# A hypergraph block on one core: blocks of other kinds on TensorE joined, low parts and weights moved between engines, a new prologue

## The chip, the cores and the metric

The kernel runs on one core of one Trainium2 chip. The metric is the device time of one execution in microseconds, here the median of three runs. Beside it stands one profiled execution, from which all rows come; its span is measured from its first to its last instruction. TensorE (PE) multiplies, VectorE (DVE), ScalarE (ACT) and GpSimd (POOL) do the elementwise work, and SyncE (SP) starts the transfers. SBUF holds tensors, PSUM takes TensorE's output, in banks of 512 fp32 columns.

## What is computed

For each of 128 graphs with 128 nodes of 256 features:

```python
H = (adj != 0)                    # incidence, 128x128
w = adj[first row]                # weight of each edge
Dn = 1 / (H @ w);  Be = 1 / H.sum(axis=0)
conv(x, W, b) = Dn * (H @ (Be * (H^T @ (x @ W^T)))) + b
h = layer_norm(relu(conv(x, W1, b1)), gamma, beta)      # 512 wide
y = conv(h, W2, b2)
out = layer_norm(x + (y + x))     # 256 wide, no scale or shift
```

Everything is fp32. The kernel keeps that precision by splitting an operand into a high part in fp32r and a low part (the rest), and adding three products: high by high, high by low, low by high.

## The kernel before

**Tiling.** Four graphs make a group (G4 = 4), so 32 groups. A group is 512 node columns. `over_groups` runs groups 0 and 1 by hand, 2 to 27 in a loop of pairs, and 28 to 31 by hand; `iteration(k, off)` is the work of one step, for group g = 2k + off. Each engine has its own order of calls, written out by hand, and every operation waits on semaphores for what it needs; an engine executes in order, so a waiting instruction holds all that is queued behind it.

**A step on TensorE.** `sums` of group g+2 (counts of the incidence and weighted sums: eight bf16 products with 3 columns), four `hidden` products of group g (24 fp32r products with 512 columns), with `square_incidence` of group g+1 (fp32, four products that show as 8 passes) between the second and the third, `mix` of group g-1 (twelve fp32r products with 256 columns, in two halves), `make_u` of g+1 in two blocks (fp32, 8 passes each), `second` of group g (48 fp32r products with 256 or 258 columns) for the four node blocks b, `turn_incidence` of group g+3 (four bf16 transposes) inside the first of these, and `turn_squares` (four fp32 transposes of `sq_all`) before the last. The fp32 and bf16 blocks are the ones "of other kinds".

**A step on the other engines.**
- ScalarE (L486 to L540): `h_block` (relu of a hidden bank into h_sb), `h_high` (h_hi), `v_high`, `square` (h_sq), `copy_inc_t_bf` and `copy_inc_t`, `u_high`, `at_high`, and last `normalise` of group g-1 (four activations into out_sb), which waits for z_shift.
- VectorE (L636 to L740): `h_variance` of g-1 from column 256 of ps_v and q_sum, `inverses` (reads the sums out of PSUM, then reciprocals), `incidence`, `v_rows`, `scale_at` (at_sb), `h_low` (h_lo, two operations of 1024 columns), `z_rows`, `z_moments`, `z_variances`, `u_low`, `sum_squares` (q_sum, reads the turned squares), `z_shifts`.
- GpSimd (L339 to L401): `h_scale` (h_rstd, a power), `edge_columns` (group_w), `weigh_edges` (edge_inc), `residual` in halves (xb_sb), `low_v` in halves (v_lo), `add_pair` twice (sq_pair), `add_squares` (sq_all), `z_scale` (z_var, then the power z_rstd), `low_at` (at_lo).
- SyncE: loads adj (four groups ahead), stores the output, sends d_inv through DRAM to spread it over the partitions, and loads x.

**Banks.** `ps_v` has four banks, `hid0` and `hid1` one each (hidden, then u), `ps_y` takes mix, and `ps_adj` takes in turn the turned incidence, the sums, the squared incidence and the turned squares. So the order of these four in a group is fixed by who has read the bank: `square_incidence` of g+1 waits for `sums_read`, and `sums` waits for `q_summed`:

```python
wait(pe, q_summed, g - 2)                    # in sums
wait(pe, sums_read, g + 2)                   # in square_incidence
wait(pe, inc_t_ready, g + 4)                 # in turn_squares
```

**Start.** Before group 0, TensorE runs products on the identity (`stay_warm`), turns the incidence and the first weights, `turn_w1` in two halves, spreads d_inv by transposes (`spread_d`), and makes u. In `first_iteration` the second weights are scaled by gamma (GpSimd), centred (`centre_w2`, VectorE) and turned (`turn_w2`), and beta's part is spread (`spread_t`, `keep_t`).

## Time and profile before

| | us |
|---|---|
| median of 3 runs | 563.72 (563.66 to 563.75) |
| the profiled execution | 565.05 |
| its span | 562.9 |
| TensorE busy | 546.0 (97%) |
| GpSimd busy | 493.3 (88%) |
| VectorE busy | 460.6 (82%) |
| ScalarE busy | 390.2 (69%) |
| DMA, mean of 16 engines | 31.8% |

Busy time of an engine is the union of its instructions' times. TensorE's products overlap: the time from one start to the next is what one costs in a stream, and the duration beside it is longer. In the timelines an entry with x8 holds eight instructions of one line in a row, and the bracket at its end tells for how long its engine was idle before it and what ended that. A wait that is shorter than about 0.1 us gets no bracket.

### The profile page before, as it was taken

How to read it: one execution, taken by the hardware profiler on the slowest of the kernel's cores; microseconds unless marked ns; L12 is line 12 of the kernel's file. 1: busy time of each engine (PE TensorE's matmuls, PEld its weight loads, DVE VectorE, ACT ScalarE, POOL GpSimd, SP SyncE). 2: the span in 40 equal slices, each digit the busy share in tenths (PEclk: the TensorE clock that was granted, in tenths of full speed). 3: DMA queues.
4: the chain of work that ended last, by engine and by line, in shares of the span. 5: the costliest groups of instructions: out<-in, count | busy, mean ns of one | idle time of the engine just before them, and what ended most of it. 6: DMA issues, size and time to landing. Idle time of an engine off the chain costs nothing. (4 is left out here: it accounts for less than half of the span.)

```text
span 562.9 us, 13325 instructions
## 1 busy us (share of the span) xinstructions
PE 546.0 (97%) x4016; PEld 498.7 (89%) x4016; DVE 460.6 (82%) x987; ACT 390.2 (69%) x612; POOL 493.3 (88%) x434
## 2 busy tenths in 40 slices
PE   8899999999999999999999999999999999999983
PEld 7789999899999999999999999999999999999962
DVE  3978888888888888888888888888888888887865
ACT  4756678677668776667877766877676777676661
POOL 3689999999999999999999999999999999998862
PEclk9999999999999999999999999999999999999997
DMA  8133244233234322333323323423323332232112
GB/s 250 45 77 109 81 114 112 57 101 103 75 112 112 84 84 93 95 91 112 105 63 102 104 75 112 112 69 83 109 88 99 112 92 76 76 94 58 39 37 75
DMA packets 60744, 51.85 MB, mean 92 GB/s; under 512 B 6452, under 2 KB 56376, under 8 KB 60728
## 3 DMA queue, kind: packets, MB, share of 16 engines
q1 hardware_dynamic: 60728, 51.65, 31.8%
q8 instruction: 8, 0.13, 0.1%
q14 instruction: 8, 0.07, 0.0%
HBM read 34.80 MB, written 16.84 MB: 92 GB/s over the span
## 5 line engine op out<-in xcount | busy, mean ns | idle before, releaser
L1012 PE MATMUL ps_v<-w_hi,h_hi 128*128 128x258 f32 x512 | 141.2, 298 | 0.3 <-ACT h_hi L494 0.3
L536 ACT ACTIVATE out_sb<-z_sb,z_shift,z_rstd 128x256 f32<-128x256 f32 x124 | 64.5, 590 | 103.6 <-DVE z_shift L740 103.6
L1012 PE MATMUL ps_v<-w_lo,h_hi 128*128 128x256 f32 x512 | 133.2, 282 | 0.0
L376 POOL TENSOR_TENSOR sq_pair<-h_sq 128x512 f32<-128x512 f32 x64 | 109.6, 1731 | 9.3 <-ACT h_sq L499 8.9
L677 DVE TENSOR_TENSOR h_lo<-h_sb,h_hi 128x1024 fp32r<-128x1024 f32 x64 | 110.4, 1725 | 4.2 <-ACT h_hi L494 1.8
L360 POOL TENSOR_TENSOR v_lo<-v_sb,v_hi 128x512 fp32r<-128x512 f32 x61 | 106.8, 1770 | 1.3 <-ACT v_hi L523 1.3
L976 PE MATMUL hid<-u_hi,w_hi 128*128 128x512 f32 x256 | 107.0, 418 | 0.4 <-ACT h_sb L486 0.4
L1012 PE MATMUL ps_v<-w_hi,h_lo 128*128 128x258 f32 x512 | 105.9, 288 | 0.5 <-DVE h_lo L677 0.5
L976 PE MATMUL hid<-u_hi,w_lo 128*128 128x512 f32 x256 | 100.9, 394 | 0.0
L1012 PEld LDWEIGHTS ps_v<-w_hi,h_hi 128*128 128x128 f32 x512 | 97.5, 190 | 0.8 <-ACT h_hi L494 0.5
L1012 PEld LDWEIGHTS ps_v<-w_lo,h_hi 128*128 128x128 f32 x512 | 96.9, 189 | 0.0
L486 ACT ACTIVATE h_sb<-hid,b_col 128x512 f32<-128x512 f32 x128 | 85.0, 679 | 16.1 <-PE hid L976 16.0
L339 POOL TENSOR_TENSOR xb_sb<-x_sb,b_half 128x512 f32<-128x512 f32 x64 | 82.8, 1295 | 0.0
L976 PE MATMUL hid<-u_lo,w_hi 128*128 128x512 f32 x256 | 80.6, 396 | 0.0
L1012 PEld LDWEIGHTS ps_v<-w_hi,h_lo 128*128 128x128 f32 x512 | 78.7, 189 | 0.7 <-DVE h_lo L677 0.7
L494 ACT ACTIVATE h_hi<-h_sb 128x1024 fp32r<-128x1024 f32 x64 | 67.4, 1053 | 1.0
L391 POOL TENSOR_TENSOR h_rstd<-h_var,minus_half 128x4 f32<-128x4 f32 (+1 forms) x33 | 37.9, 1150 | 34.3 <-DVE h_var L700 34.3
L719 DVE SCALAR_TENSOR_TENSOR z_sb<-xb_sb,ps_y 128x512 f32<-128x512 f32 x64 | 44.0, 688 | 27.8 <-PE ps_y L1032 26.2
L950 PE MATMUL hid<-at_sb,x_sb 128*128 128x128 f32 x496 | 65.4, 275 | 0.3 <-DVE at_sb L665 0.3
L499 ACT ACTIVATE h_sq<-h_sb 128x1024 f32<-128x1024 f32 x64 | 63.9, 1043 | 0.0
L950 PEld LDWEIGHTS hid<-at_sb,x_sb 128*128 128x128 f32 x496 | 60.8, 192 | 0.5 <-DVE at_sb L665 0.5
L711 DVE SCALAR_TENSOR_TENSOR v_sb<-ps_v,h_rstd,t_all 128x256 f32<-128x256 f32 x128 | 53.2, 477 | 7.3 <-POOL h_rstd L391 6.2
(132 smaller groups left out, 1078.3 us busy)
## 6 DMA issues: line engine op xcount, KB each, us to landing
x_sb<-in_x SPq DMA_DIRECT2D x32, 512.0 KB, 3.6
out<-out_sb SPq DMA_DIRECT2D x31, 512.0 KB, 3.4
adj_sb<-in_adj SPq DMA_DIRECT2D x32, 256.0 KB, 3.7
d_inv_all<-d_inv_rows SPq DMA_DIRECT2D x30, 256.0 KB, 3.6
w_rows<-in_L_gnn_W SPq DMA_DIRECT2D x2, 512.0 KB, 5.2
out<-out_sb SPq DMA_DIRECT2D x2, 256.0 KB, 2.1
d_inv_rows<-d_inv SPq DMA_DIRECT2D x30, 2.0 KB, 3.4
gamma_all<-in_L_gnn_gamma SPq DMA_DIRECT2D x1, 256.0 KB, 8.0
```

The source lines that it names most:

```text
L339: nc.gpsimd.tensor_tensor(xb_sb[:, p, 2 * q:2 * q + 2], x_sb[:, p, 2 * q:2 * q + 2], b2_half[:, :, :], ALU.add).then_inc(xb_ready, 1)
L360: nc.gpsimd.tensor_tensor(v_lo[:, rows], v_sb[:, rows], v_hi[:, rows].bitcast(F32), ALU.subtract).then_inc(v_lo_ready, 1)
L376: nc.gpsimd.tensor_tensor(sq_pair[:, i], h_sq[:, 2 * i], h_sq[:, 2 * i + 1], ALU.add).then_inc(pair_ready, 1)
L486: nc.scalar.activation(h_sb[:, hb], ps_hid[hb % 2][:, :], ACT.Relu, bias=b1_col[:, hb:hb + 1]).then_inc(h_ready, 1)
L494: nc.scalar.activation(h_hi[:, two], h_sb[:, two], ACT.Copy).then_inc(h_hi_ready, 1)
L499: nc.scalar.activation(h_sq[:, two], h_sb[:, two], ACT.Square).then_inc(sq_ready, 1)
L536: nc.scalar.activation(out_sb[:, p, b], z_sb[:, b], ACT.Identity, scale=z_rstd[:, b:b + 1], bias=z_shift[:, b:b + 1]).then_inc(out_ready, 1)
L677: nc.vector.tensor_tensor(h_lo[:, two], h_sb[:, two], h_hi[:, two].bitcast(F32), ALU.subtract).then_inc(h_lo_ready, 1)
L711: nc.vector.scalar_tensor_tensor(v_sb[:, b], ps_v[:, b, 0:d_in], h_rstd[:, b:b + 1], t_all[:, :], ALU.mult, ALU.add).then_inc(v_ready, 1)
L950: last = nc.tensor.matmul(u_bank(k, off, db)[:, j * P:(j + 1) * P], x_sb[:, p, j, db * P:(db + 1) * P], at_sb[:, p, j], start=True, stop=True)
L976: last = nc.tensor.matmul(acc[:, :], w[:, db, cols], u[:, db], start=(i == 0), stop=(i == len(terms) - 1))
L1012: last = nc.tensor.matmul(ps_v[:, b, 0:n], h[:, hb, nodes_b], w[:, hb, 0:n], start=(piece == 0 and i == 0), stop=(piece == 2 and i == 1))
```

## The change

TensorE: `square_incidence(g+1)` moves to the head of the step, directly before `sums(g+2)`; the two `make_u` come together, directly before `turn_incidence(g+3)`, all ahead of `second`. `turn_squares` keeps its place before the last `second`. The sums go to bank ps_y (ps_adj for group 0) and wait there for `z_rows` of the group before; `square_incidence` now waits for `q_summed`. The turned squares of group 0 go to the last 128 columns of the four ps_v banks.

VectorE: `sum_squares` of g-1 opens the step (it closed the one before); `h_variance` is split in `h_means` and `h_variances`, through the sum in PSUM times -1/512^2 times itself; `read_sums` is apart from `inverses`, later in the step; `scale_at` comes before `v_rows`; `low_v` is done here, in place of GpSimd; `u_low` and the z operations interleave otherwise.

GpSimd: loses `low_v` and `weigh_edges`; `residual` of the first half comes before `h_scale`; `edge_columns` stands between `z_scale` and `low_at`; beta's product waits for the centring.

ScalarE: takes `weigh_edges`, as four activations with a scale per partition; `normalise` of g-2 opens the step; the incidence copies stand between the two `u_high`.

Start: two of four identity products are gone, `sums(0, 0)` comes before `turn_w1`, the second half of `turn_w1` behind `square_incidence(0, 0)`, `turn_incidence(0, 1)` between the two `make_u`, and `sums(0, 1)` behind the first hidden product.

```diff
-        def adj_bank(k, off):
+        def turned_inc(k, off):
...
-        def turned_bank(k, off):
-            return ps_y if isinstance(k, int) and grp(k, off) == 0 else ps_adj
+        def sums_bank(k, off):
+            return ps_adj if isinstance(k, int) and grp(k, off) == 0 else ps_y
+        def turned_squares(k, off):
+            if isinstance(k, int) and grp(k, off) == 0:
+                return ps_v[:, :, 512 - P:512]
+            return ps_adj[:, :].rearrange("p (j i) -> p j i", i=P)
         def u_bank(k, off, db):
...
+            pool.wait_ge(w2_centring, 2 + DB)
...
                 if last:
                     last_iteration(k, off)
                     return
+                residual(k, off, 0)
                 h_scale(k, off - 1, (0, 1))
-                if exists(k, off + 3):
-                    edge_columns(k, off + 3)
-                if exists(k, off + 2):
-                    weigh_edges(k, off + 2)
-                residual(k, off, 0)
-                low_v(k, off - 1, 0)
-                low_v(k, off - 1, 1)
                 residual(k, off, 1)
                 add_pair(k, off, 0)
                 add_pair(k, off, 1)
                 add_squares(k, off)
                 z_scale(k, off - 1, (0, 1))
-                if not last:
-                    low_at(k, off + 1)
+                if exists(k, off + 3):
+                    edge_columns(k, off + 3)
+                low_at(k, off + 1)
...
+            def weigh_edges(k, off):
+                g, p = grp(k, off), off % 2
+                wait(act, inv_ready, g + 1)
+                wait(act, inc_t_ready, g + 1)
+                wait(act, s_done, g - 1)
+                for j in range(G4):
+                    last = nc.scalar.activation(edge_inc[:, p, j], inc_t[:, p, j], ACT.Copy, scale=inv[:, j:j + 1])
+                last.then_inc(edge_inc_ready, 1)
             def normalise(k, off):
...
-                square(k, off, 0)
...
+                square(k, off, 0)
...
-                at_high(k, off)
+                weigh_edges(k, off + 2)
...
+                at_high(k, off)
...
             def last_iteration(k, off):
+                normalise(k, off - 2)
...
+                if not (isinstance(k, int) and grp(k, off) < 2):
+                    normalise(k, off - 2)
                 h_block(k, off, 0)
                 h_block(k, off, 1)
                 v_high(k, off - 1, 0)
                 h_high(k, off, 0)
+                h_block(k, off, 2)
                 v_high(k, off - 1, 1)
-                h_block(k, off, 2)
                 h_block(k, off, 3)
                 h_high(k, off, 1)
                 square(k, off, 0)
                 square(k, off, 1)
+                u_high(k, off + 1, 0)
                 if exists(k, off + 3):
                     copy_inc_t_bf(k, off + 3)
-                for db in range(DB):
-                    u_high(k, off + 1, db)
-                if exists(k, off + 3):
                     copy_inc_t(k, off + 3)
-                if not last:
-                    at_high(k, off + 1)
-                normalise(k, off - 1)
+                u_high(k, off + 1, 1)
+                if exists(k, off + 2):
+                    weigh_edges(k, off + 2)
+                at_high(k, off + 1)
...
+            def read_sums(k, off):
+                g = grp(k, off)
+                wait(dve, sums_done, g + 1)
+                wait(dve, d_inv_ready, g)
+                nc.vector.tensor_reduce(sums8[:, :], sums_bank(k, off)[:, 0:6 * G4].rearrange("p (j w) -> p j w", w=3),
+                                        AX.X, ALU.add).then_inc(sums_read, 1)
             def inverses(k, off):
...
-                wait(dve, sums_done, g + 1)
-                nc.vector.tensor_reduce(sums8[:, :], adj_bank(k, off)[:, 0:6 * G4].rearrange("p (j w) -> p j w", w=3),
-                                        AX.X, ALU.add).then_inc(sums_read, 1)
...
             def sum_squares(k, off):
...
-                nc.vector.tensor_reduce(q_sum[:, :], turned_bank(k, off)[:, :].rearrange("p (j i) -> p j i", i=P),
-                                        AX.X, ALU.add).then_inc(q_summed, 1)
-            def h_variance(k, off, halves):
+                nc.vector.tensor_reduce(q_sum[:, :], turned_squares(k, off), AX.X, ALU.add).then_inc(q_summed, 1)
+            def h_means(k, off, halves):
...
-                nc.vector.tensor_scalar(h_mean[:, cols], ps_v[:, cols, d_in], 1.0 / d_hid, None, ALU.mult
+                if isinstance(k, int) and g == 0:
+                    dve.wait_ge(sq_turned, 1)
+                nc.vector.tensor_scalar(h_mean[:, cols], ps_v[:, cols, d_in], -1.0 / (d_hid * d_hid), None, ALU.mult
...
-                nc.vector.scalar_tensor_tensor(mean_sq[:, cols], h_mean[:, cols], -1.0, h_mean[:, cols],
-                                               ALU.mult, ALU.mult).then_inc(mean_sq_ready, n)
+                nc.vector.tensor_tensor(mean_sq[:, cols], ps_v[:, cols, d_in], h_mean[:, cols], ALU.mult
+                                        ).then_inc(mean_sq_ready, n)
+            def h_variances(k, off, halves):
+                g, cols, n = grp(k, off), slice(2 * halves[0], 2 * halves[-1] + 2), len(halves)
+                done = 2 * g + halves[-1] + 1
...
+            read_sums(0, 0)
...
+            scale_at(0, 0)
...
-            scale_at(0, 0)
...
+                scale_at(k, off + 1)
...
-                sum_squares(k, off)
-            def low_v_half(k, off):
-                n = 2 * grp(k, off) + 1
-                dve.wait_ge(v_hi_ready, n + 1)
-                dve.wait_ge(y_done, 2 * n - 2)
-                nc.vector.tensor_tensor(v_lo[:, 2:4], v_sb[:, 2:4], v_hi[:, 2:4].bitcast(F32), ALU.subtract
-                                        ).then_inc(v_lo_half_ready, 1)
+            def low_v(k, off, q):
...
-                h_variance(k, off - 1, (0, 1))
+                sum_squares(k, off - 1)
+                h_means(k, off - 1, (0, 1))
+                h_variances(k, off - 1, (0, 1))
...
-                low_v_half(k, off - 1)
+                low_v(k, off - 1, 0)
+                low_v(k, off - 1, 1)
...
-                h_variance(k, off - 1, (0, 1))
+                sum_squares(k, off - 1)
+                h_means(k, off - 1, (0, 1))
+                h_variances(k, off - 1, (0, 1))
+                if exists(k, off + 3):
+                    incidence(k, off + 3)
+                scale_at(k, off + 1)
+                v_rows(k, off - 1, 0)
+                if exists(k, off + 2):
+                    read_sums(k, off + 2)
+                v_rows(k, off - 1, 1)
                 if exists(k, off + 2):
                     inverses(k, off + 2)
-                if exists(k, off + 3):
-                    incidence(k, off + 3)
-                v_rows(k, off - 1, 0)
-                v_rows(k, off - 1, 1)
-                if not last:
-                    scale_at(k, off + 1)
+                low_v(k, off - 1, 0)
                 h_low(k, off, 0)
                 z_rows(k, off - 1, 0)
+                low_v(k, off - 1, 1)
+                h_low(k, off, 1)
                 z_moments(k, off - 1, 0)
-                h_low(k, off, 1)
                 z_rows(k, off - 1, 1)
+                u_low(k, off + 1, 0)
                 z_moments(k, off - 1, 1)
                 z_variances(k, off - 1, 0)
                 z_variances(k, off - 1, 1)
-                if not last:
-                    u_low(k, off + 1, 0)
-                    u_low(k, off + 1, 1)
-                sum_squares(k, off)
+                u_low(k, off + 1, 1)
                 z_shifts(k, off - 1)
             over_groups(dve, iteration)
             v_rows(PAIRS - 1, 1, 0)
-            h_variance(PAIRS - 1, 1, (1,))
+            h_means(PAIRS - 1, 1, (1,))
+            h_variances(PAIRS - 1, 1, (1,))
             z_rows(PAIRS - 1, 1, 0)
             v_rows(PAIRS - 1, 1, 1)
             z_moments(PAIRS - 1, 1, 0)
...
             def turn_incidence(k, off):
...
-                wait(pe, at_ready, g - 1)
-                if isinstance(k, int) and g == 2:
-                    pe.wait_ge(u_lo_ready, 2)
+                if isinstance(k, int) and g in (2, 3):
+                    pe.wait_ge(at_ready, 2)
+                    wait(pe, inc_t_ready, g)
+                else:
+                    wait(pe, at_ready, g - 1)
...
-                    last = nc.tensor.transpose(adj_bank(k, off)[:, j * 64:(j + 1) * 64].bitcast(BF16), inc_bf[:, j],
+                    last = nc.tensor.transpose(turned_inc(k, off)[:, j * 64:(j + 1) * 64].bitcast(BF16), inc_bf[:, j],
...
             def sums(k, off):
-                g, bank = grp(k, off), adj_bank(k, off)
+                g, bank = grp(k, off), sums_bank(k, off)
...
-                if not (isinstance(k, int) and g == 3):
-                    wait(pe, q_summed, g - 2)
+                if isinstance(k, int) and g == 3:
+                    pe.wait_ge(t_ready, 1)
+                elif isinstance(k, int) and g == 2:
+                    pe.wait_ge(sums_read, 2)
+                elif not (isinstance(k, int) and g < 2):
+                    wait(pe, z_ready, 2 * (g - 3))
...
             def square_incidence(k, off):
-                g, p, bank = grp(k, off), off % 2, adj_bank(k, off)
+                g, p = grp(k, off), off % 2
...
-                if isinstance(k, int) and g < 2:
-                    pe.wait_ge(sums_read, g + 1)
-                elif exists(k, off + 1):
-                    wait(pe, sums_read, g + 2)
+                if isinstance(k, int) and g == 0:
+                    pe.wait_ge(sums_read, 1)
+                elif isinstance(k, int) and g == 1:
+                    pe.wait_ge(u_lo_ready, 2)
...
+                    if exists(k, off + 1):
+                        wait(pe, inc_t_ready, g + 2)
...
-                    last = nc.tensor.matmul(bank[:, j * P:(j + 1) * P], inc_t[:, p, j], edge_inc[:, p, j],
+                    last = nc.tensor.matmul(ps_adj[:, j * P:(j + 1) * P], inc_t[:, p, j], edge_inc[:, p, j],
...
             def turn_squares(k, off):
...
-                if isinstance(k, int) and g == 0:
-                    pe.wait_ge(t_ready, 1)
-                elif exists(k, off + 3):
+                first = isinstance(k, int) and g == 0
+                if exists(k, off + 3) and not first:
...
-                elif exists(k, off + 1):
-                    wait(pe, at_ready, g + 2)
-                else:
+                elif not exists(k, off + 3):
+                    wait(pe, at_ready, min(g + 2, GROUPS))
...
+                turned = turned_squares(k, off)
...
-                    last = nc.tensor.transpose(turned_bank(k, off)[:, j * P:(j + 1) * P], sq_all[:, j * P:(j + 1) * P], ident[:, :])
+                    last = nc.tensor.transpose(turned[:, j], sq_all[:, j * P:(j + 1) * P], ident[:, :])
...
             def second(k, off, b, pieces=(0, 1, 2)):
...
-                        if piece != 1:
-                            wait(pe, h_lo_ready, 2 * g + (piece + 2) // 2)
...
+                        if b == 0 and h is h_lo and hb % 2 == 0:
+                            wait(pe, h_lo_ready, 2 * g + hb // 2 + 1)
...
-                    if isinstance(k, int) and g == 0:
-                        pe.wait_ge(q_summed, 1)
+                    if b == 0 and exists(k, off + 3):
+                        wait(pe, sums_read, g + 4)
...
-                        if isinstance(k, int) and g == GROUPS - 2 and q == 1:
-                            pe.wait_ge(v_lo_half_ready, 1)
-                        else:
-                            wait(pe, v_lo_ready, 2 * g + q + 1)
+                        wait(pe, v_lo_ready, 2 * g + q + 1)
...
-            stay_warm(4)
+            stay_warm(2)
+            sums(0, 0)
...
-            sums(0, 0)
-            turn_w1(1)
...
-            turn_incidence(0, 1)
+            turn_w1(1)
...
             nc.tensor.transpose(ps_hid[0][:, 0:HB], b1_rows[:, :], ident[0:HB, 0:HB]).then_inc(b1_turned, 1)
             make_u(0, 0, 0)
+            turn_incidence(0, 1)
             make_u(0, 0, 1)
-            sums(0, 1)
             def first_iteration(k, off):
                 pe.wait_ge(w1_lo_ready, DB)
                 pe.wait_ge(b1_ready, 1)
                 hidden(k, off, 0)
+                sums(k, off + 1)
                 hidden(k, off, 1)
                 spread_d(k, off + 1)
...
-                turn_incidence(k, off + 2)
...
+                turn_incidence(k, off + 2)
...
+                sums(k, off + 2)
...
-                sums(k, off + 2)
...
-                pe.wait_ge(sums_read, 3)
...
                 if last:
                     last_iteration(k, off)
                     return
+                square_incidence(k, off + 1)
                 if exists(k, off + 2):
                     sums(k, off + 2)
-                hidden(k, off, 0)
-                hidden(k, off, 1)
-                if not last:
-                    square_incidence(k, off + 1)
-                hidden(k, off, 2)
-                hidden(k, off, 3)
+                for hb in range(HB):
+                    hidden(k, off, hb)
                 mix(k, off - 1, 0)
                 mix(k, off - 1, 1)
-                if not last:
-                    make_u(k, off + 1, 0)
+                make_u(k, off + 1, 0)
+                make_u(k, off + 1, 1)
+                if exists(k, off + 3):
+                    turn_incidence(k, off + 3)
                 second(k, off, 0, (0,))
-                if not last:
-                    make_u(k, off + 1, 1)
-                second(k, off, 0, (1,))
                 mix(k, off - 1, 2)
                 mix(k, off - 1, 3)
-                if exists(k, off + 3):
-                    turn_incidence(k, off + 3)
-                second(k, off, 0, (2,))
+                second(k, off, 0, (1, 2))
                 second(k, off, 1)
                 second(k, off, 2)
                 turn_squares(k, off)
```

## Rows read from the trace of the kernel before

**Rows 1.** The page: busy time by engine; groups by line with idle time before.
```profile
PE 546.0 (97%) x4016; PEld 498.7 (89%) x4016; DVE 460.6 (82%) x987; ACT 390.2 (69%) x612; POOL 493.3 (88%) x434
...
L536 ACT ACTIVATE out_sb<-z_sb,z_shift,z_rstd 128x256 f32<-128x256 f32 x124 | 64.5, 590 | 103.6 <-DVE z_shift L740 103.6
```

**Rows 2.** Busy time by stretch: PE, PEld, DVE, ACT, POOL, clock, DMA share, GB/s.
```profile
50.00:520.00 470.00, 469.60 (x3491) 431.65 (x3490) 395.68 (x845) 340.03 (x534) 433.27 (x366) 1.00 0.32 92
520.00:562.90 42.90, 31.41 (x198) 26.63 (x196) 29.10 (x70) 20.51 (x32) 26.29 (x26) 0.90 0.15 50
```

**Rows 3.** TensorE's timeline, around two turnings: start, duration, what.
```profile
282.17 0.40 PE L1012 MATMUL ps_v<-w_hi,h_lo 128*128 128x258 f32 x2
282.50 0.66 PE L992 MATMUL ps_adj<-ident,sq_all 128*128 128x128 f32 x4
...
283.12 0.28 PE L1012 MATMUL ps_v<-w_lo,h_hi 128*128 128x256 f32 x1
...
299.19 0.66 PE L992 MATMUL ps_adj<-ident,sq_all 128*128 128x128 f32 x4
```

**Rows 4.** GpSimd's timeline, one steady group.
```profile
270.39 0.21 POOL L345 COPY group_w<-edge_parts 128x12 bf16 x1
...
277.60 3.46 POOL L376 TENSOR_TENSOR sq_pair<-h_sq 128x512 f32<-128x512 f32 x2
281.14 1.31 POOL L385 TENSOR_TENSOR sq_all<-sq_pair 128x512 f32<-128x512 f32 x1
...
283.74 1.28 POOL L352 TENSOR_TENSOR at_lo<-at_sb,at_hi 128x512 fp32r<-128x512 f32 x1
```

**Rows 5.** TensorE's timeline, around blocks of other kinds, groups 0 and 15.
```profile
34.12 0.24 PE L924 MATMUL ps_adj<-count_w,inc_bf 128*128 128x3 bf16 x4
...
34.64 0.40 PE L976 MATMUL hid<-u_hi,w_lo 128*128 128x512 f32 x1
...
275.31 1.05 PE L950 MATMUL hid<-at_sb,x_sb 128*128 128x128 f32 x8
...
276.33 0.28 PE L1012 MATMUL ps_v<-w_lo,h_hi 128*128 128x256 f32 x1
...
284.44 0.26 PE L924 MATMUL ps_adj<-count_w,inc_bf 128*128 128x3 bf16 x4
...
284.98 0.40 PE L976 MATMUL hid<-u_hi,w_lo 128*128 128x512 f32 x1
```

**Rows 6.** VectorE's timeline, one steady group, and two operations near the end.
```profile
276.91 1.75 DVE L677 TENSOR_TENSOR h_lo<-h_sb,h_hi 128x1024 fp32r<-128x1024 f32 x1
...
283.19 0.69 DVE L683 TENSOR_REDUCE q_sum<-ps_adj 128x4 f32<-128x512 f32 x1 [0.96 <-PE ps_adj L992]
283.80 1.24 DVE L740 SCALAR_TENSOR_TENSOR z_shift<-z_mv,z_rstd 128x4 f32<-128x4 f32 x1
...
539.40 0.69 DVE L832 TENSOR_TENSOR v_lo<-v_sb,v_hi 128x512 fp32r<-128x512 f32 x1 [1.56 <-ACT v_hi L523]
540.01 1.22 DVE L677 TENSOR_TENSOR h_lo<-h_sb,h_hi 128x1024 fp32r<-128x1024 f32 x1
```

**Rows 7.** ScalarE's timeline, one steady group.
```profile
272.22 1.05 ACT L494 ACTIVATE h_hi<-h_sb 128x1024 fp32r<-128x1024 f32 x1
273.17 0.62 ACT L523 ACTIVATE v_hi<-v_sb 128x512 fp32r<-128x512 f32 x1
...
274.80 0.69 ACT L486 ACTIVATE h_sb<-hid,b_col 128x512 f32<-128x512 f32 x1 [0.44 <-PE hid L976]
275.52 1.06 ACT L494 ACTIVATE h_hi<-h_sb 128x1024 fp32r<-128x1024 f32 x1
276.48 1.99 ACT L499 ACTIVATE h_sq<-h_sb 128x1024 f32<-128x1024 f32 x2
```

**Rows 8.** TensorE's timeline, in the first 22 us.
```profile
13.87 0.48 PE L976 MATMUL hid<-u_hi,w_hi 128*128 128x512 f32 x1
...
21.18 1.07 PE L1065 MATMUL ps_v<-ident,w_centred 128*128 128x128 f32 x8 [1.30 <-DVE w_centred L770]
```

37 lines of the change are left out of this document (16 added, 21 removed).

## The prediction, made before the changed kernel was timed

> **What bounds the kernel now.** I read the page first, then the table by stretches, then TensorE's timeline in one steady group, then the other engines beside it. TensorE is busy for 546.0 of 562.9 us [rows 1]. In the 470 us between 50 and 520 us it is busy for 469.60, at a granted clock of 1.00 (the 2.4 GHz level), while VectorE has 395.68 (84%) and GpSimd 433.27 (92%) [rows 2]. So the steady part is TensorE's issue stream, and a change gains there only what that stream holds beyond its products. Outside it, TensorE is busy for 31.41 of the last 42.90 us [rows 2]; the start I read from its own rows.
>
> One group of four graphs takes, from one turning of h's squares to the next, 16.69 us (282.50 to 299.19) [rows 3]. The next period is 16.61, and they alternate; the mean I use is 16.66. There are 27 such periods between the second turning and the third from the end.
>
> One engine is nearly late. GpSimd's sum of the squares ends at 282.45 (281.14 plus 1.31 [rows 4]) and the turning starts at 282.50; the two products before it began at 282.17 and go at 0.12 each, so it could have started at 282.41 [rows 3]. This is the only wait in the group.
>
> **Blocks of other kinds on TensorE.** The change puts the fp32 block of square_incidence before the bf16 block of sums, and both make_u before the bf16 turn_incidence, so a group returns to fp32r products 3 times instead of 6. Is a return dear? An fp32 block of 8 passes spans 1.05 us with a last pass of 0.28, so a pass is issued each 0.11 (0.77 over 7). From its start to the second fp32r product behind it there are 1.02 us (275.31 to 276.33) [rows 5]: 8 passes are 0.89, the first product 0.12, and the return costs 0.01. For bf16, the block of sums and the first product of 512 columns behind it take 0.54 (284.44 to 284.98) [rows 5]; 8 short products at 0.026 and one of 0.233 are 0.44, so that return costs 0.10. Where an fp32 block stood before the sums it is 0.52 (34.12 to 34.64) [rows 5]. So joining saves 0.02, since both bf16 blocks still stand right before fp32r products. I count it at 0 to 0.04 a group. The other reading, 0.09 for each of three returns, is a rival.
>
> What TensorE gains is the wait at the turning. From the last two products before it to the second behind it there are 0.95 us (282.17 to 283.12) [rows 3]; without a wait 2 x 0.12, 4 x 0.11 and 0.12 are 0.80. So 0.15 goes here, and 0.20 in the group behind it, if sq_all is early. TensorE's floor becomes 16.66 - 0.18 = **16.48 us**.
>
> **The port.** h_lo on VectorE (both inputs in SBUF) takes 1.22 with GpSimd idle and 1.75 beside sq_pair, while two sq_pair take 3.46 where two sums like sq_all take 2.6 [rows 4, 6]. z_shift, an operation of 128x4, takes 1.24, because at_lo started 0.06 before it: both end at 285.02 to 285.04 [rows 4, 6]. Who comes first keeps the other out until its own end. The Trainium skill has this as a rule against the change (SBUF — State Buffer, "Who interferes with whom"): a VectorE instruction with two SBUF inputs contends with a GpSimd one that reads SBUF, and low_v becomes such an instruction.
>
> **The other engines, part by part.**
> - low_v leaves GpSimd (two operations of 1.3 to 1.73 each, by sq_all and sq_pair [rows 4]) for VectorE (0.69 each alone, 0.61 to the next issue [rows 6]). VectorE's operations then sum to about 13.5 of 16.5 us, without collisions.
> - weigh_edges leaves GpSimd for ScalarE, as 4 activations of 128x128. No such form is in the steady trace. Bounds: one copy of 128x512, 0.62 [rows 7], and four of 128x256 at 0.59 [rows 1], 2.4; I take 1.0. ScalarE waits 103.6 us in 31 groups for z_shift [rows 1], 3.3 a group, so either is hidden. normalise moves behind the next group's start, into that idle time.
> - h_mean reads PSUM twice, in as many operations: nothing. inverses comes 3 us later in the group; its two DMAs on SP, and load_x queued behind them, still have 8 us or more before scale_at and make_u want them: hidden. sums waits for z_rows of the group before, 5 us early.
>
> **The new wait.** square_incidence now opens the group, in the bank where the squares stood, so it waits for sum_squares, which itself moved behind z_shift. All of TensorE is queued behind it. Its chain, from 0 at the head of the group: square 0.89, sums 0.21, hidden(0) and (1) 2.89 give 3.99. ScalarE answers 0.20 later and runs, issue to issue, h_sb 0.59, v_hi 0.52, h_hi 0.95, h_sb 0.59, v_hi 0.52, h_sb 0.72, h_hi 0.96, h_sq 1.04 to its end [rows 7]: 10.1. h_lo(1) holds the port from 9.2 to 10.4. From that release to the end of z_rstd I take what stands in the trace, 5.1 (278.66 to about 283.76) [rows 4, 6]: 15.5. Then z_shift. The change puts edge_columns (0.21 [rows 4]) between z_rstd and at_lo, so z_shift comes about 0.1 before at_lo is issued and gets the port behind the copy, ending at 15.65 to 15.85. sum_squares takes 0.69 [rows 6], overlapped by 0.08, plus 0.05 to TensorE: **16.3 to 16.5**. If TensorE waits, its first load (0.12 in the mean [rows 1]) shows, 0.10. So the period is 16.48 (chain early) to 16.61 (copy in the way). I take **16.54**.
>
> A second ring is close: z_rstd, at_lo, residual(0), behind which h_raw gets the port 1.8 us into the group; h_rstd until 3.4 or 3.6, v_rows, inverses, low_v(0) at 6.6 to 6.8. mix wants v_lo at 6.9: a cover of 0.1 to 0.3.
>
> **Start and end.** sums(0,0) comes 1.3 earlier with two warm products gone. But w1's second half is now turned behind square_incidence, ScalarE copies it before it spreads d_inv, and turn_incidence(0,1), now between the two make_u, is copied ahead of u_hi. hidden(0,0) starts near 15.2 instead of 13.87 [rows 8]. Against that, w_centred no longer shares the port with w_beta, so the wait of 1.30 for it goes [rows 8], and two smaller ones; the first turning comes 1.1 earlier. Then group 1 opens with a wait for sum_squares(0), about 1.0, and its mix waits 0.3 to 0.7. Sum at the second turning: 0, from -1.5 to +1.5.
>
> In the last groups edge_columns is absent, so at_lo does come in before z_shift: 1.25 once, at the head of group 30, less 0.1 from v_lo. End: **+1.1**.
>
> **Sum.** 27 x (16.54 - 16.66) = -3.2; start 0; end +1.1: -2.1 us. The profiled execution has a span of 562.9 and took 565.05, 1.33 over the median of 563.72. The saving is the same against each: 560.8 of span, **561.6** for the median.
>
> **Rivals.**
> 1. Joining pays 0.09 for each return and nothing new waits: 27 x 0.43 = 11.7 less, plus 1.1: 553. That the passes account for a whole block speaks against it. 5%.
> 2. The period is the floor of 16.48 and the start gains 1: -4.9 - 1 + 1.1, 558.9. For it: z_shift may slip past the short copy. 22%.
> 3. Slower: z_shift loses the port to at_lo in every group, between z_rstd and sum_squares. Price 1.28 less 0.2, so 17.6 a group: 27 x 0.94 + 1.1 = +26, 590. It decides once z_shift comes after at_lo's issue, 0.1 later than I have it. 9%.
> 4. The rings are nearly tied with the floor. 0.1 to 0.2 more in either (v_lo at 7.1, a later h_lo) gives 16.70 to 16.75, +1.1 to +2.4, and +1.1 for the end: 566 to 567. 21%.
> 5. What is moved moves nothing: the 0.15 at the turning comes back at the head, 563 to 565. 15%.
> 6. Both low_v meet sq_pair: 2 x 0.69 in the chain, 17.9, so 27 x 1.26 + 1.1 = +35, 599. My places for them, 6.1 and 8.4, are before sq_pair at 10.2. This is where the skill's rule (same page and section) would bite. 2%.
>
> **Chances.** My forecast has the remaining 26%. The range reaches from beyond rival 2 to beyond rival 4, by the start's bounds: **556.5 to 570**, leaving out rivals 1, 3 and 6. A measurement of this kernel can tell about 0.2% (1.1 us) from no change. Faster, below 562.6: most of the forecast (23), rivals 1 and 2, 50%. Slower, above 564.85: rivals 3, 4 and 6 less a little, 30%. Between: 20%.
>
> **What would show it.** Right: turnings 16.5 to 16.6 apart; sq_all ending 0.3 before the turning; z_shift under 0.4; 0 to 0.15 of waiting before square_incidence, put down to q_sum; ScalarE no longer 3 us idle for z_shift. Wrong: z_shift at 1.2 in steady groups (rival 3); a wait for v_lo at mix (rival 4); less than 1.0 from an 8-pass block's start to the second product behind it (rival 1). A slower TensorE in the first 10 us, with warm products gone, would spoil the start.

## The result, and the profile after

The changed kernel takes **568.64 us** (median of 6 runs, 568.22 to 570.07) where the kernel before takes 564.42 in the same comparison: a ratio of 1.0075, with an interval of 1.0061 to 1.0089. It is slower by 4.2 us. The forecast was 561.6 and faster; the range up to 570 holds the time. The profiled execution has a span of 566.9 against 562.9.

The page of the changed kernel, busy time by engine and the row of normalise, beside [rows 1]:

```profile
PE 543.6 (96%) x4012; PEld 499.5 (88%) x4012; DVE 451.2 (80%) x1048; ACT 422.1 (74%) x732; POOL 339.9 (60%) x343
...
L537 ACT ACTIVATE out_sb<-z_sb,z_shift,z_rstd 128x256 f32<-128x256 f32 x124 | 64.4, 590 | 44.5 <-DVE z_shift L750 44.5
```

Busy time by stretch of the changed kernel, beside [rows 2]:

```profile
50.00:520.00 470.00, 466.69 (x3490) 432.94 (x3490) 384.08 (x898) 369.31 (x647) 289.53 (x283) 1.00 0.34 93
520.00:566.90 46.90, 34.76 (x217) 29.42 (x215) 32.44 (x79) 22.63 (x35) 23.39 (x25) 0.92 0.14 45
```

GpSimd is relieved as meant, by 153 us. But TensorE, which stood still for 0.4 us of the middle stretch [rows 2], now does so for 3.3 us. Where the 4 us lie is read from the turnings of the squares (turn_squares on TensorE, numbered by group), by subtraction (the last column is run 11, the best kernel of the experiments below):

| stretch, us | before | changed | only two moves |
|---|---|---|---|
| start to turning 0 | 33.69 | 33.62 | 33.99 |
| turning 0 to 1 | 15.48 | 17.66 | 15.02 |
| 27 periods, 1 to 28 | 449.85 | 451.45 | 445.14 |
| turning 28 to the end | 63.88 | 64.17 | 61.85 |
| span | 562.9 | 566.9 | 556.0 |

The timelines of the changed kernel, all engines put in order of time: the ends of the 27 periods and two groups between them, beside [rows 3, 4, 6]. The head of a group is the start of its square_incidence, TensorE's first work of the step:

```profile
51.28 0.60 PE L1020 MATMUL ps_adj<-ident,sq_all 128*128 128x128 f32 x4
...
285.31 0.60 PE L1020 MATMUL ps_adj<-ident,sq_all 128*128 128x128 f32 x4
...
286.16 0.20 POOL L350 COPY group_w<-edge_parts 128x12 bf16 x1
286.24 0.16 DVE L750 SCALAR_TENSOR_TENSOR z_shift<-z_mv,z_rstd 128x4 f32<-128x4 f32 x1 [1.43 <-POOL z_rstd L398]
286.31 1.28 POOL L357 TENSOR_TENSOR at_lo<-at_sb,at_hi 128x512 fp32r<-128x512 f32 x1
286.72 0.69 DVE L691 TENSOR_REDUCE q_sum<-ps_adj 128x4 f32<-128x512 f32 x1 [0.32 <-issue]
...
287.62 1.16 PE L969 MATMUL ps_adj<-edge_inc,inc_t 128*128 128x128 f32 x8 [0.27 <-DVE q_sum L691]
...
302.30 0.60 PE L1020 MATMUL ps_adj<-ident,sq_all 128*128 128x128 f32 x4
...
303.21 0.16 DVE L750 SCALAR_TENSOR_TENSOR z_shift<-z_mv,z_rstd 128x4 f32<-128x4 f32 x1 [1.42 <-POOL z_rstd L398]
303.29 0.68 DVE L691 TENSOR_REDUCE q_sum<-ps_adj 128x4 f32<-128x512 f32 x1
...
304.18 1.07 PE L969 MATMUL ps_adj<-edge_inc,inc_t 128*128 128x128 f32 x8
...
502.73 0.60 PE L1020 MATMUL ps_adj<-ident,sq_all 128*128 128x128 f32 x4
```

z_shift gets the port behind the short copy and takes 0.16, and in the group of 303 TensorE goes on without a wait. In the group of 286, q_sum starts 0.32 after z_shift's end, with nothing that the profile shows to wait for ("issue"), while in the other it starts 0.08 ahead of that end: 0.40 late. The periods alternate, about 16.48 and 16.99. The table of waits of VectorE counts these stops:

```profile
DVE z_shift L750 <- POOL z_rstd L398: 43.4, 30, 1.7
...
DVE q_sum L691 <- issue: 3.9, 12, 0.4
```

In code, q_sum is now the first instruction of VectorE's loop body, and a turn of the loop is two groups.

**Group 0 and group 1.** The first product of hidden(0,0), and the timelines around group 1, in the changed kernel:

```profile
15.56 0.47 PE L1005 MATMUL hid<-u_hi,w_hi 128*128 128x512 f32 x1 [0.81 <-ACT u_hi L521]
...
32.74 1.28 ACT L529 ACTIVATE edge_inc<-inc_t,inv 128x128 f32<-128x128 f32 x4 [2.55 <-DVE inv L656]
...
34.89 1.14 ACT L509 ACTIVATE at_hi<-at_sb 128x512 fp32r<-128x512 f32 x2
...
35.31 1.13 PE L969 MATMUL ps_adj<-edge_inc,inc_t 128*128 128x128 f32 x8 [1.09 <-DVE q_sum L691]
...
35.59 2.80 POOL L357 TENSOR_TENSOR at_lo<-at_sb,at_hi 128x512 fp32r<-128x512 f32 x2 [3.14 <-ACT at_hi L509]
...
39.60 1.01 POOL L388 TENSOR_TENSOR h_rstd<-h_var,minus_half 128x4 f32<-128x4 f32 x1
...
39.70 1.09 DVE L673 TENSOR_TENSOR at_sb<-ps_adj,d_inv_all 128x512 f32<-128x512 f32 x1 [2.45 <-DMA d_inv_all<-d_inv_rows]
40.67 0.90 DVE L721 SCALAR_TENSOR_TENSOR v_sb<-ps_v,h_rstd,t_all 128x256 f32<-128x256 f32 x2
...
43.61 0.39 PE L1057 MATMUL ps_y<-v_lo,at_hi 128*128 128x256 f32 x1 [0.82 <-DVE v_lo L845]
```

Two waits of TensorE, 1.09 at the head and 0.82 at mix, are 1.91 of the 2.18 us that this group lost. **The end.** Where edge_columns is absent, at_lo comes first, z_shift takes 1.24 and the head waits 1.12, in a period of 17.26:

```profile
520.07 1.28 POOL L357 TENSOR_TENSOR at_lo<-at_sb,at_hi 128x512 fp32r<-128x512 f32 x1
520.13 1.24 DVE L750 SCALAR_TENSOR_TENSOR z_shift<-z_mv,z_rstd 128x4 f32<-128x4 f32 x1 [1.72 <-POOL z_rstd L398]
...
522.12 1.13 PE L969 MATMUL ps_adj<-edge_inc,inc_t 128*128 128x128 f32 x8 [1.12 <-DVE q_sum L691]
```

### The profile page after: what moved, and what is told of

Read it like the earlier page. It is cut to its first block and busy times, and to the rows that moved or that the text cites. A ratio compares the mean times of both kernels' runs of the same rounds, so it can differ in the third digit from the quotient of the medians.

```text
span 566.9 us, 13451 instructions
## 1 busy us (share of the span) xinstructions
PE 543.6 (96%) x4012; PEld 499.5 (88%) x4012; DVE 451.2 (80%) x1048; ACT 422.1 (74%) x732; POOL 339.9 (60%) x343
## 5 line engine op out<-in xcount | busy, mean ns | idle before, releaser
L373 POOL TENSOR_TENSOR sq_pair<-h_sq 128x512 f32<-128x512 f32 x64 | 84.6, 1341 | 179.9 <-ACT h_sq L491 179.9
L478 ACT ACTIVATE h_sb<-hid,b_col 128x512 f32<-128x512 f32 x128 | 87.5, 684 | 73.6 <-PE hid L1005 73.6
L1005 PE MATMUL hid<-u_hi,w_hi 128*128 128x512 f32 x256 | 104.4, 408 | 1.1 <-ACT u_hi L521 0.8
L1040 PE MATMUL ps_v<-w_hi,h_lo 128*128 128x258 f32 x512 | 103.6, 284 | 1.0 <-DVE h_lo L685 1.0
L685 DVE TENSOR_TENSOR h_lo<-h_sb,h_hi 128x1024 fp32r<-128x1024 f32 x64 | 80.0, 1250 | 11.4 <-ACT h_hi L486 8.4
L979 PE MATMUL hid<-at_sb,x_sb 128*128 128x128 f32 x496 | 60.6, 275 | 0.0
L1005 PEld LDWEIGHTS hid<-u_hi,w_hi 128*128 128x128 f32 x256 | 48.1, 188 | 12.0 <-issue 1.0
L1005 PEld LDWEIGHTS hid<-u_lo,w_hi 128*128 128x128 f32 x256 | 48.1, 188 | 11.8 <-DVE u_lo L678 0.3
L979 PEld LDWEIGHTS hid<-at_sb,x_sb 128*128 128x128 f32 x496 | 58.2, 192 | 0.2
L1005 PEld LDWEIGHTS hid<-u_hi,w_lo 128*128 128x128 f32 x256 | 48.2, 188 | 9.6
```

The costliest lines, as they stand in the source:

```text
L373: nc.gpsimd.tensor_tensor(sq_pair[:, i], h_sq[:, 2 * i], h_sq[:, 2 * i + 1], ALU.add).then_inc(pair_ready, 1)
L478: nc.scalar.activation(h_sb[:, hb], ps_hid[hb % 2][:, :], ACT.Relu, bias=b1_col[:, hb:hb + 1]).then_inc(h_ready, 1)
L685: nc.vector.tensor_tensor(h_lo[:, two], h_sb[:, two], h_hi[:, two].bitcast(F32), ALU.subtract).then_inc(h_lo_ready, 1)
L979: last = nc.tensor.matmul(u_bank(k, off, db)[:, j * P:(j + 1) * P], x_sb[:, p, j, db * P:(db + 1) * P], at_sb[:, p, j], start=True, stop=True)
L1005: last = nc.tensor.matmul(acc[:, :], w[:, db, cols], u[:, db], start=(i == 0), stop=(i == len(terms) - 1))
L1040: last = nc.tensor.matmul(ps_v[:, b, 0:n], h[:, hb, nodes_b], w[:, hb, 0:n], start=(piece == 0 and i == 0), stop=(piece == 2 and i == 1))
```

## The experiments

Periods are read from the turnings of each profile; medians are of all runs of a kernel. The kernel before had medians of 564.1 to 565.2 beside them.

### The jump

**Run 1.** One line is moved:

```diff
 # VectorE, iteration and last_iteration
-                sum_squares(k, off - 1)
                 h_means(k, off - 1, (0, 1))
...
                 z_shifts(k, off - 1)
+                sum_squares(k, off)
```

> The changed kernel, with sum_squares(k, off) back at the end of VectorE's iteration, behind z_shifts, so that it no longer is the first instruction behind the loop's jump; order of all operations unchanged. Theory J (the jump): the changed kernel's turnings alternate 16.48 and 16.99 apart, because in every second group VectorE starts q_sum about 0.3 to 0.5 late, straight behind the jump of its loop of two groups, and square_incidence waits for it. Then the wait before square_incidence goes in the loop, all periods are 16.48 to 16.50, and 13 long periods lose 0.5 each: 6.5 less, about 562.1. Rival R (a ring over two groups, a buffer or a transfer of one parity): q_sum is late whatever stands before it, the alternation stays, 568.6. Rival C (the chain through z_rstd and z_shift is simply longer than the group): all periods 16.73, 568.6.

Measured: 564.45; ratio to the kernel before 0.999 (0.9974 to 1.0006). The timelines in a group that was long:

```profile
284.66 0.16 DVE L750 SCALAR_TENSOR_TENSOR z_shift<-z_mv,z_rstd 128x4 f32<-128x4 f32 x1 [1.41 <-POOL z_rstd L398]
284.74 0.68 DVE L691 TENSOR_REDUCE q_sum<-ps_adj 128x4 f32<-128x512 f32 x1
...
285.65 1.16 PE L969 MATMUL ps_adj<-edge_inc,inc_t 128*128 128x128 f32 x8
```

The stop and the wait are gone and the periods are 16.48 and 16.58: 5.2 us less over the 27. The time came out 2.3 over what theory J gave: 1.0 of it lies ahead of the first turning, at 34.65 in this profile instead of 33.62 (The start, below), and 1.2 is what is left of the alternation, 0.10 in every second period. This stands at TensorE's head of the group, ahead of and in square_incidence, with no wait named.

**Run 2.** `over_groups` for VectorE alone runs four groups per turn.

> The changed kernel, with VectorE's loop alone written out for four groups per turn (6 turns instead of 13); the other engines keep two groups per turn. Theory J: a long period (16.99) only where VectorE jumps, so 6 or 7 of them instead of 13: 3.1 to 3.6 less, about 565.2, with three periods of 16.48 between two long ones. Rival R: the long periods still alternate, 568.6. Rival C: no change, 568.6.

Measured: 566.66; ratio 1.0041 (1.0027 to 1.0055). Between two turns of VectorE's loop the periods go 16.48, 16.50 to 16.58, 16.48, 16.97. Its timeline with and without the jump:

```profile
285.88 0.68 DVE L701 TENSOR_REDUCE q_sum<-ps_adj 128x4 f32<-128x512 f32 x1
...
319.24 0.69 DVE L701 TENSOR_REDUCE q_sum<-ps_adj 128x4 f32<-128x512 f32 x1 [0.31 <-issue]
```

The stop follows VectorE's jump, not a parity: theory J stands, R and C fall. The Trainium skill (Advanced Engine Details and Errata, "Control Flow Timing") gives a compare-and-branch about 108 ns. The 0.40 measured here from one q_sum to the other is more, and the measurement decides; what else than the branch stands in it, no run shows.

### The joined blocks

**Run 4.** Run 1's kernel with the blocks parted:

```diff
                 square_incidence(k, off + 1)
-                if exists(k, off + 2):
-                    sums(k, off + 2)
-                for hb in range(HB):
+                hidden(k, off, 0)
+                if exists(k, off + 2):
+                    sums(k, off + 2)
+                for hb in range(1, HB):
                     hidden(k, off, hb)
...
                 make_u(k, off + 1, 0)
+                second(k, off, 0, (0,))
                 make_u(k, off + 1, 1)
```

> The kernel of the first run of this set (sum_squares ahead of the jump), with TensorE's blocks parted again: sums stands behind hidden(0) instead of behind square_incidence, and make_u(1) with turn_incidence behind the first piece of second(0). A group then returns to fp32r products five times instead of three, twice from fp32 blocks standing alone. My count (a return from fp32 costs 0.01, from bf16 0.10 whatever stands before it): periods 0 to 0.04 longer than in that kernel, 0 to +1.1 us. Rival (each return costs 0.09 to 0.1): periods 0.18 longer, +5 us. If both kernels wait somewhere in a group, this is read from the spans of the blocks alone.

Measured: 574.01; ratio 1.0161 (1.0144 to 1.0178), the periods 16.92 in the mean. Both theories missed the time. TensorE's timeline:

```profile
257.53 1.13 PE L969 MATMUL ps_adj<-edge_inc,inc_t 128*128 128x128 f32 x8
258.41 0.48 PE L1005 MATMUL hid<-u_hi,w_hi 128*128 128x512 f32 x1
...
259.90 0.25 PE L951 MATMUL ps_y<-count_w,inc_bf 128*128 128x3 bf16 x4
...
260.12 0.48 PE L1005 MATMUL hid<-u_hi,w_hi 128*128 128x512 f32 x1
```

Its VectorE, in another group:

```profile
294.30 0.43 DVE L640 TENSOR_SCALAR inc_bf<-adj_sb 128x512 bf16<-128x512 f32 x1 [1.12 <-PE ps_y L953]
```

The fp32 block costs 0.88 to the next start, its 8 passes and no more. From start to start the blocks themselves come to 0.02 less a group than in run 1, in the mean (the new bf16 return is 0.10 in hidden, and the fp32 blocks give it back). The 0.39 lie elsewhere: 0.27 are stretched starts at mix, and 0.16 those before square_incidence. With sums 1.5 us later, what hangs on it is later too: VectorE's inc_bf, with scale_at and v_rows behind it, waits 0.9 in the mean for sums in every group, and never did in run 1. So the parting as such cost nothing, and the loss goes with the place of sums. The edit also moved make_u(1), and no run moves sums alone.

**Run 14.** The two moves alone (run 11, below), with both make_u and turn_incidence joined.

> The kernel before with the two moves only (557.37, all periods 16.487), and in addition both make_u and turn_incidence joined on TensorE as in the changed kernel; square_incidence and sums stay where the kernel before has them. My count (joining saves 0.01 to 0.02 a group, since the changed kernel with its waits mended runs at 16.475): periods 16.475 to 16.487, 557.0 to 557.4. Rival J (a return to fp32r products costs 0.09): 0.18 less a group, 552.5.

Measured: 557.58, ratio 0.9865 (0.9846 to 0.9884); periods 16.480 beside 16.487 in run 11. Joining these blocks saves 0.007 a group. Rival J, which gave 0.18, falls.

### Group 1

**Runs 3, 5, 6, 10 and 13** move scale_at behind the rows in group 1 ("rows"), and at_high ahead of weigh_edges in ScalarE's first iteration ("hi"):

```diff
 # "rows", VectorE, in group 1 only
-                scale_at(k, off + 1)
                 v_rows(k, off - 1, 0)
...
                 low_v(k, off - 1, 0)
+                scale_at(k, off + 1)
 # "hi", ScalarE, first iteration; in runs 10 and 13 the copies of incidence 3 go ahead too
+                at_high(k, off)
+                at_high(k, off + 1)
                 weigh_edges(k, off + 2)
                 copy_inc_t_bf(k, off + 3)
                 copy_inc_t(k, off + 3)
-                at_high(k, off)
-                at_high(k, off + 1)
```

Run 3, the changed kernel with "rows":

> The changed kernel, with scale_at in group 1 alone moved behind v_rows, inverses and the first low_v. Theory D (the transfer): in group 1 the changed kernel's at_sb waits 2.45 us for the transfer of d_inv_all, v_rows, inverses and low_v stand behind it, and mix waits 0.82 for v_lo. Then this wait goes: turning 0 to turning 1 takes 16.85 instead of 17.66, 0.8 less, about 567.8. The wait of 1.1 for q_sum at the head of the group stays. Rival: v_lo is late by ScalarE's v_hi (which stands behind two h_sb) and not by the transfer: mix waits as before, 568.6.

Measured: 571.38, ratio 1.0106 (1.0081 to 1.0131), turning 0 to 1 18.22 instead of 17.66. Worse, though another 1.2 us of the profile lie ahead of the first turning (34.85), where "rows" is not yet at work. Theory D falls as it stood: VectorE now waits for h_rstd instead, and mix still waits 0.82.

```profile
41.92 0.88 DVE L721 SCALAR_TENSOR_TENSOR v_sb<-ps_v,h_rstd,t_all 128x256 f32<-128x256 f32 x2 [3.41 <-POOL h_rstd L388]
```

Run 5, run 1's kernel with "hi":

> The kernel with sum_squares ahead of the jump (564.45 in the run before), and on ScalarE's first iteration at_high(0) and at_high(1) ahead of weigh_edges(2). Theory H: the wait of mix in group 1 (0.82) comes of weigh_edges(2), which waits 2.55 us for inv and holds up both at_hi; GpSimd's at_lo and residual then stand before h_rstd, 39.6 to 40.6. But the transfer of d_inv_all ends scale_at at about the same time (40.8 in the changed kernel), so this alone frees nothing: turning 0 to turning 1 stays at 17.6 to 17.75, 0 to 0.1 less. Rival (the transfer isn't tied, it was only waited for in the shade of h_rstd): with at_hi early the wait goes by itself, 16.9 to 17.0, 0.8 less.

Run 6, with "hi" and "rows":

> As the run before of this set, and scale_at in group 1 behind v_rows, inverses and the first low_v. Theory H: both causes of mix's wait are gone: turning 0 to turning 1 16.85 to 16.95 instead of 17.74, 0.8 less than the kernel with sum_squares ahead of the jump, about 563.6. Rival: ScalarE's v_hi, behind two h_sb, is as late as h_rstd was: 17.6 to 17.7.

Measured: 565.33 and 565.22 (ratios 1.0017, 1.0006 to 1.0028, and 0.9997, 0.9980 to 1.0013), turning 0 to 1 18.68 and 18.72. mix waits no more, but both are longer than run 1 (17.74). at_lo, earlier, runs beside d_inv, which takes 0.97 instead of 0.16. The head waits 1.88 and 1.90 instead of 1.1, and after that wait the granted clock falls. Run 5, stretches of one us (the third number from the end is the granted clock; it was 1.00 from 36 to 37):

```profile
37.00:38.00 1.00, 1.00 (x12) 0.85 (x8) 0.46 (x2) 0.00 (x0) 0.82 (x1) 0.77 1.06 115
38.00:39.00 1.00, 1.00 (x4) 0.74 (x3) 0.00 (x0) 0.00 (x0) 1.00 (x2) 0.50 0.89 207
```

The clock is at 0.50, the 1.2 GHz level, until 41, and hidden takes 7.22 instead of 5.68. The slower hidden also covers mix's wait, so these two runs decide nothing about it.

Run 10, the three repairs of run 9 (below) with "hi", the copies and q_sum ahead of t_all, and run 13, the same with "rows":

> The kernel before of this set, and in the first iteration ScalarE's at_high(0), at_high(1) and the copies of incidence 3 ahead of weigh_edges(2), VectorE's q_sum ahead of t_all. Theory H: mix's wait of 0.82 in group 1 goes, as it did when at_hi alone was moved; the wait at the head stays at 1.1 to 1.4, below the 1.9 at which TensorE's clock fell there; 0.5 to 0.8 less, 561.0. Rival: at_lo, earlier now, holds the port against d_inv and u_lo, the head's wait grows to 1.9, the granted clock falls again and the group takes 18.7 instead of 17.7: 562.7.

> The kernel with three repairs and the earlier at_hi in the first iteration (561.17), and scale_at in group 1 behind v_rows, inverses and the first low_v. In that kernel h_rstd was ready at 40.0 and VectorE waited for d_inv_all until 41.8, while in the run that only put the rows first h_rstd was the late one (41.9). Theory B (both, one behind the other): with both out of the way mix's wait of 0.82 goes, turning 0 to turning 1 17.45 to 17.55 instead of 18.32, 0.8 less: 560.4. Rival (ScalarE's v_hi behind two h_sb): the wait stays, 18.3.

Measured: 561.17, ratio 0.9948 (0.9935 to 0.9962), with turning 0 to 1 of 18.32; and 560.41, ratio 0.9926 (0.9906 to 0.9946), with 17.24. Run 10's VectorE and TensorE, and below them run 13's:

```profile
41.78 1.07 DVE L675 TENSOR_TENSOR at_sb<-ps_adj,d_inv_all 128x512 f32<-128x512 f32 x1 [2.63 <-DMA d_inv_all<-d_inv_rows]
...
45.68 0.39 PE L1059 MATMUL ps_y<-v_lo,at_hi 128*128 128x256 f32 x1 [0.82 <-DVE v_lo L848]
```

```profile
38.65 0.88 DVE L723 SCALAR_TENSOR_TENSOR v_sb<-ps_v,h_rstd,t_all 128x256 f32<-128x256 f32 x2 [0.91 <-POOL h_rstd L388]
...
42.76 0.28 PE L1063 MATMUL ps_y<-v_lo,at_hi 128*128 128x256 f32 x1
```

In run 10 theory H falls: mix waits 0.82 as before. The head waits 1.47, and the granted clock stays at 1.00. The time came out at the 561.0 that was expected, but run 9 without "hi" has it too (561.13), and turning 0 to 1 was 17.72 there: "hi" alone gained nothing. Only with both away does the wait go: theory B stands, with 1.08 less from run 10 to run 13 where 0.8 was expected. In the changed kernel h_rstd ends at 40.61 and scale_at, behind its transfer, lets v_rows in at 40.67: two causes end together, and taking away either alone leaves the other.

### The start

**Run 7** is run 1's kernel with four products on the identity in place of two, and **run 16** is the kernel before once more.

```diff
 # run 7, TensorE, before group 0
-            stay_warm(2)
+            stay_warm(4)
             sums(0, 0)
```

> The kernel with sum_squares ahead of the jump, and four warm products instead of two before sums(0,0), as the kernel before had them. In the profiled executions so far TensorE's fp32 passes fall from 0.213 to 0.11 us (the 1.2 and the 2.4 GHz level) at 7.9 us in the kernel before, at 6 in the changed kernel and at 10.6 to 11.4 in the four experiments, and the first turning stands at 33.62 to 33.69 with the early rise and 34.5 to 35.1 with the late one. Theory W: the two warm products less let the rise come late in most executions. With four it comes near 8, the first turning at 33.7 to 34.0, and the median is 0.6 to 0.9 less than 564.45. Rival: the moment of the rise changes from execution to execution whatever stands there: no difference in the median, 564.4 plus 0.2.

> The kernel before, once more, for the start of another execution: the moment at which TensorE's passes fall from 0.213 to 0.11 us (7.9 in the first profile of it, 6 to 11.4 in those of the changed kernel and its variants). If this moment is the program's, it is 7.9 again and the first turning 33.7; if it changes from execution to execution it can lie up to 3 us later, with the first turning up to 1 us later.

Measured, with four warm products: 562.97, ratio 0.9976 (0.9964 to 0.9988), by the medians 1.5 less than run 1 and by the ratios 0.8; but its first turning is at 34.71, not earlier as theory W has it. What the profile shows as gained in the loop, 1.2 us, is that the periods are all 16.48 from the second on: the 0.10 at TensorE's head is gone. It is gone in runs 9, 10 and 13 too, which also have the two more products ahead of the loop; why is open. The kernel before, once more (565.29), has its first turning at 33.69 again. The same fp32 block in the changed kernel, in run 1 and in the kernel before again:

```profile
8.81 1.16 PE L969 MATMUL ps_adj<-edge_inc,inc_t 128*128 128x128 f32 x8
```

```profile
9.09 1.92 PE L969 MATMUL ps_adj<-edge_inc,inc_t 128*128 128x128 f32 x8
```

```profile
9.82 1.16 PE L940 MATMUL ps_adj<-edge_inc,inc_t 128*128 128x128 f32 x8
```

In the block of 1.92 a pass takes 0.213 from start to start, in those of 1.16 it takes 0.11. The granted clock of the profile reads 1.00 in both, so that the first is the 1.2 GHz level and the second the 2.4 one is inferred from the passes. With the prologue of the kernel before (five profiles, runs 11, 14 and 15 among them) the last slow pass starts at 6.3 to 7.7 and the first turning at 33.66 to 33.99. With that of the changed kernel, two warm products or four (13 profiles), it starts anywhere from 5.4 to 11.4; the first turning lies at 33.4 to 34.1 where it is 7.0 or less, and at 34.5 to 35.1 where it is 8.7 or more. The profile of the changed kernel caught an early one. So its prologue goes with a looser moment; which of its moves does that is open. With two warm products six of nine profiles have the last slow pass at 10.3 or later, with four none of four (5.7 to 9.8), so some part of theory W may hold; four profiles do not settle it.

### The port

**Run 8** lets GpSimd wait for z_shift where edge_columns is absent; **run 12** puts edge_columns behind low_at everywhere. Both start from run 1.

```diff
 # run 8, GpSimd
                 if exists(k, off + 3):
                     edge_columns(k, off + 3)
+                else:
+                    pool.wait_ge(z_shift_ready, grp(k, off))
                 low_at(k, off + 1)
```

> The kernel with sum_squares ahead of the jump, and in the groups without edge_columns GpSimd waits for z_shift before low_at. Theory P (the port): where edge_columns doesn't stand between z_rstd and at_lo, at_lo comes first and z_shift takes as long as it (1.2 us), q_sum is late and square_incidence waits 1.1 once, in the last groups (a period of 17.26 there). With the wait z_shift takes 0.16 and the period is 16.1 to 16.2: 1.1 less, about 563.3. Rival: q_sum is late there for another reason: 17.26 stays, no change.

> The kernel with sum_squares ahead of the jump (564.45), with edge_columns behind low_at in every group instead of before it. Theory P (the port): at_lo then starts ahead of z_shift in every group, z_shift takes 1.2 instead of 0.16, q_sum is 1.05 later and square_incidence waits for it 0.8 to 1.1: periods 17.3 to 17.6, 27 x 0.95 = 26 more, about 590. Rival (the short copy doesn't decide who comes first): z_shift still slips in, periods 16.48 to 16.58, 564.5.

Measured: 563.12, ratio 0.9979 (0.9966 to 0.9993), the period of 17.26 now 16.19; and 593.58, ratio 1.052 (1.050 to 1.054), periods 17.54 and 17.65. Run 12's timelines:

```profile
298.49 1.28 POOL L357 TENSOR_TENSOR at_lo<-at_sb,at_hi 128x512 fp32r<-128x512 f32 x1
298.55 1.24 DVE L750 SCALAR_TENSOR_TENSOR z_shift<-z_mv,z_rstd 128x4 f32<-128x4 f32 x1 [1.41 <-POOL z_rstd L398]
...
300.62 1.16 PE L969 MATMUL ps_adj<-edge_inc,inc_t 128*128 128x128 f32 x8 [0.94 <-DVE q_sum L691]
```

A lead of 0.06 us for at_lo costs 0.94 to 1.1 in every group. This is what the Trainium skill says (SBUF — State Buffer, "Who interferes with whom"): issue order, not the shape of the operation, decides who blocks. The traces agree: the same z_shift takes 1.24 behind at_lo and 0.16 ahead of it.

**Run 9** puts the repairs together (runs 1, 7 and 8):

> The changed kernel with three repairs together: sum_squares ahead of the jump, four warm products, and GpSimd's wait for z_shift where edge_columns is absent. Theory: the gains add, since they lie in different groups: from 562.97 (the first two) 1.3 less for the end, 561.7, 0.5% under the kernel before. Rival: the period of 16.48 without the 0.10 of every second group, which came with the four warm products, isn't held when the program changes elsewhere: 562.9.

Measured: 561.13, ratio 0.9949 (0.9936 to 0.9962). They add, and the 0.10 stays away.

### The moves alone

**Run 11** is the kernel before with low_v on VectorE and weigh_edges on ScalarE, nothing else; **run 15** with weigh_edges alone.

```diff
 # on the kernel before; GpSimd
-                    weigh_edges(k, off + 2)
-                low_v(k, off - 1, 0)
-                low_v(k, off - 1, 1)
 # ScalarE
                     copy_inc_t(k, off + 3)
+                if exists(k, off + 2):
+                    weigh_edges(k, off + 2)
 # VectorE (run 11 only)
                     scale_at(k, off + 1)
+                low_v(k, off - 1, 0)
                 h_low(k, off, 0)
                 z_rows(k, off - 1, 0)
+                low_v(k, off - 1, 1)
```

> The kernel before, with only two moves of the change: low_v from GpSimd to VectorE and weigh_edges (from group 3 on) from GpSimd to ScalarE; TensorE's order, the banks and sum_squares as before. Theory S (the squares): the 0.15 to 0.20 of waiting at the turning is all that TensorE loses in a group of the kernel before beyond its products, and GpSimd's load causes it. Then the periods fall from 16.66 to 16.50 to 16.53 with no block joined: 27 x 0.14 = 3.8 less, about 561 beside 564.7 of the kernel before. Rival J (joining pays): the wait goes, but each group keeps 0.05 to 0.1 that only joined blocks save: periods 16.58, 2.2 less. Rival N: z_shift or v_lo becomes late in its place: no gain.

> The kernel before with one move only: weigh_edges from group 3 on from GpSimd to ScalarE; low_v stays on GpSimd. Theory L (GpSimd's load as such): 1.0 us less on GpSimd is more than the 0.15 to 0.20 by which sq_all was late, so the periods fall to 16.49 as with both moves, 557.4. Theory K (the collisions on the port: low_v on GpSimd stretches h_lo from 1.2 to 1.8, h_lo(1) then stretches the first sq_pair to 2.2): the collisions stay, the periods are 16.55 to 16.66, 560 to 564.

Measured: **557.37**, ratio 0.9876 (0.9859 to 0.9892), and 559.46, ratio 0.9904 (0.9886 to 0.9921). Run 11's timelines, and run 15's GpSimd below:

```profile
275.02 2.74 POOL L368 TENSOR_TENSOR sq_pair<-h_sq 128x512 f32<-128x512 f32 x2 [4.70 <-ACT h_sq L486]
277.84 1.30 POOL L377 TENSOR_TENSOR sq_all<-sq_pair 128x512 f32<-128x512 f32 x1
...
279.83 0.60 PE L991 MATMUL ps_adj<-ident,sq_all 128*128 128x128 f32 x4
```

```profile
274.77 3.15 POOL L376 TENSOR_TENSOR sq_pair<-h_sq 128x512 f32<-128x512 f32 x2 [0.35 <-ACT h_sq L497]
277.99 1.30 POOL L385 TENSOR_TENSOR sq_all<-sq_pair 128x512 f32<-128x512 f32 x1
...
279.57 0.60 PE L1001 MATMUL ps_adj<-ident,sq_all 128*128 128x128 f32 x4
```

sq_all ends 0.69 before the turning in run 11 and 0.28 before it in run 15, where the kernel before had 0.05, and the mean period is 16.487 and 16.489. Theory S stands. In run 15 sq_pair still collides (3.15 for two), so it is GpSimd's load that had to go, by 1 us a group, and theory L stands against K. Its time missed, though, by 2.1 (557.4 expected): in the profiles 1.1 of it lies in the last two periods (16.03 and 15.62, where run 11 has 15.90 and 14.63), so low_v's move pays there and not in the loop. Run 11 beats both kernels: everything else in the change took back its gain and 4 us more.

## Why the prediction was wrong

- **TensorE is the bound, and its floor is 16.48.** Right: 16.475 with the waits mended, 16.487 with no block joined (16.48 in run 14, with some joined and no new wait at the head).
- **Joining saves 0 to 0.04 a group.** Right: 0.007 in run 14, 0.012 from run 11 to run 7.
- **The gain is the wait at the turning, and GpSimd's relief frees it.** Right, and its size too: 0.17 in the mean in run 11.
- **The new wait.** This is the first step that failed. The chain itself held: z_shift ends 15.75 after the head (287.62 to 303.37), where 15.65 to 15.85 stood. From q_sum's end (286.72 and 0.69) to TensorE there are 0.20, not 0.05, which puts an undisturbed chain at 16.5, level with the floor. What was missing is the place of sum_squares in the loop: first behind VectorE's jump, 0.40 late once in two groups, a term that the sum did not have. With q_sum ahead of the jump (run 1) the mean was 16.53, and 5.2 us were back. The mean period was 16.72 instead of 16.54: 451.45 less 27 x 16.54 is 4.9 us. With 2.1 of the start and -0.8 of the end that is the miss of the span (-2.1 forecast, +4.0 measured); 0.7 more is the kernel before, 564.42 here and 563.72 then. I had weighed q_sum's move against z_shift and never looked at what it did to the loop.
- **The start: 0 at the second turning.** The second step that failed. The head's wait (1.0 forecast, 1.09) and mix's (0.3 to 0.7, 0.82) were there; the 1.1 that the first turning was to come earlier was not (0.07). The wait of 1.30 for w_centred did go, but hidden(0,0) started at 15.56, not 15.2, and what else took the rest back stays open. As for mix's wait, I had not seen its causes: weigh_edges(2) on ScalarE, which waits 2.55 for inv with both at_hi behind it, and scale_at ahead of v_rows while its transfer was still on its way. Run 13 without both has 17.24. Of moved steps, those in the first groups have no slack from a group before.
- **The end: +1.1.** The mechanism was right and its price too (1.12, gone in run 8); its net was only +0.3, since the last groups gained elsewhere.
- **The rivals.** Rival 4 came nearest in time (566 to 567), in part by luck, by rings 0.1 to 0.2 longer; only the ring of q_sum was, by the jump, and the one of v_lo never waited in the loop. Rival 3's price was right where its condition was made true: 17.6 a group and 590 forecast, 17.6 and 593.6 in run 12. Rival 5 had a part of it: what the turning gave came back at the head, in every second group. Rival 2's floor held in every second group alone, and rivals 1 and 6 did not occur.

## What to carry to other kernels

Split a change into its moves before believing in the sum of them: here two moves of load gave 1.2%, and the reordering around them cost 2%. An instruction that others wait for should not be the first of a loop's body on its engine (here that was 5.2 us); look for "issue" stops of regular count. And an engine's move of an operation past another in the first groups should be checked against what that operation waits for there, since a transfer that is hidden in the steady part may not be.

## What was not expected of the hardware

- The first instruction behind VectorE's jump came 0.31 to 0.40 late; at the head of TensorE's own loop body 0.10 were lost in some programs (runs 1 and 2) and nothing in others that differ by two products ahead of the loop (run 7). Why is open.
- A wait of 1.9 us at the head of a group was followed by a granted clock of 0.50, the 1.2 GHz level, within 2 us of TensorE's return (runs 5 and 6), for some 3 us, at a price of 1.5; waits of 1.1 and 1.47 in the same place were not.
- With the changed prologue TensorE's passes went over from 0.213 to 0.11 us anywhere from 5.4 to 11.4 us, with the other from 6.3 to 7.7, worth 1 us at the first turning.
